# Expert down products with tokens on partitions, and weights applied to each expert's sum

### What does this kernel compute?

```python
x = x + 0.5 * moe0(layernorm(x));  x = x + mamba(layernorm(x));  x = x + 0.5 * moe0(layernorm(x))
x = x + 0.5 * moe1(layernorm(x));  x = x + attn(layernorm(x));   x = x + 0.5 * moe1(layernorm(x))

# moe0: 8 experts, hidden 192.  moe1: 8 experts, hidden 256, and one shared expert of weight 1
comb = top-2 of 8 router logits, softmax over the two, zero elsewhere     # (tokens, 8)
y_e  = (silu(x @ W1[e]) * (x @ W3[e])) @ W2[e]                            # every expert, every token
out  = sum over e of comb[:, e] * y_e   (+ the shared expert in moe1)
```

### What was edited?

A down product now has the activations of 128 tokens as its weights and a 128-column block of W2 as its moving operand, so its sum has tokens on partitions. One step makes one expert's sum for 256 tokens; VectorE then adds it to x with the token's weight as the scalar of each partition ("acc"). Gone are the bf16 parts of the weights, "rt_c", "spread", "cb", "ye" and "yt". The sums use one PSUM bank in the first four calls and three (the scan's two as well) in the last four. The number of late warming steps goes from 7 to 1, the scan's outputs multiplied by GpSimd from every fourth to every third, and PLAN has new numbers for all steps (left out below).

```diff
-WARM_STEPS, LATE_WARM_STEPS, WARM_PRODUCTS = 20, 7, 5
+WARM_STEPS, LATE_WARM_STEPS, WARM_PRODUCTS = 20, 1, 5
...
+def parts_of(layer, e):
     if layer == 1:
-        return k
...
+        return [(e, j, 0, P) for j in range(PAIR)]
+    block = 3 * (e // 2) + e % 2
+    rows = [(0, P), (0, P // 2)] if e % 2 == 0 else [(P // 2, P), (0, P)]
+    return [((block + j) // PAIR, (block + j) % PAIR, a, b) for j, (a, b) in enumerate(rows)]
...
     span, n = divmod(state, STATES)
-    return n % 4 == 1
+    return n % 3 == 1
...
+def out_banks(call):
+    return (0, 1, 2) if call > 3 else (0,)
...
-                elif k == "spread":
-                    pe.wait_ge(comb_copied, s.prep + 1)
...
-                    for j in range(spread_blocks(s.layer, s.k)):
-                        at = selector(s.layer, s.k, j) * P
-                        ins = nc.tensor.matmul(misc[:, j * W:(j + 1) * W], sel[:, at:at + P],
-                                               comb3_t[:, s.prep % 2, :], start=True, stop=True)
...
                 elif k == "down":
...
-                    for j in range(PAIR):
-                        at = ((s.layer * PAIRS[0] + s.k) * PAIR + j) * P
-                        ins = nc.tensor.matmul(y_ps[:, 0:W], w_down[:, at:at + P],
-                                               val[:, s.b % VAL_RING, j, :],
-                                               start=s.first and j == 0, stop=s.last and j == PAIR - 1)
+                    pe.wait_ge(act_done, s.needs + 1)
+                    if s.out_from is not None:
+                        pe.wait_ge(acc_done, s.out_from + 1)
+                    parts = parts_of(s.layer, s.e)
+                    for t in range(TILES):
+                        for i, (pair, j, a, b) in enumerate(parts):
+                            at = ((s.layer * PAIRS[0] + pair) * PAIR + j) * P
+                            slot = all_pairs().index((s.call, pair)) % VAL_RING
+                            ins = nc.tensor.matmul(y_of[s.bank][:, tiles[t]], val[a:b, slot, j, tiles[t]],
+                                                   w_down[a:b, at:at + P],
+                                                   start=i == 0, stop=i == len(parts) - 1)
                     ins.then_inc(down_done, 1)
...
-                elif k == "spread":
...
-                    nc.scalar.activation(spread_w[:, s.buf, 0:blocks, :], two(misc)[:, 0:blocks, :],
-                                         ACT.Copy).then_inc(spread_full, 1)
...
-                elif k == "ye":
...
-                    nc.scalar.activation(y_t[:, :], y_ps[:, 0:W], ACT.Copy).then_inc(y_copied, 1)
...
+                elif k == "acc":
+                    if s.first:
+                        x_wait(dve, s)
+                        dve.wait_ge(comb_ready, s.prep + 1)
                     else:
...
+                        dve.wait_ge(acc_done, s.no)
+                    dve.wait_ge(down_done, s.no + 1)
+                    xs, sums = x_of[s.span], y_of[s.bank]
+                    if (s.layer, s.e) == (1, SHARED_PAIR):
+                        ins = stt(xs, sums[:, 0:W].rearrange("p (t d) -> p t d", t=TILES), 0.5, xs,
+                                  ALU.mult, ALU.add)
+                    else:
+                        for t in range(TILES):
+                            ins = stt(xs[:, t, :], sums[:, t * P:(t + 1) * P],
+                                      comb[:, s.prep % 2, t, s.e:s.e + 1], xs[:, t, :], ALU.mult, ALU.add)
+                    ins.then_inc(acc_done, 1)
...
-                elif k == "cb" and s.by_pool:
-                    v = val[:, s.b % VAL_RING, :, :]
-                    pool.wait_ge(act_done, s.b + 1)
-                    pool.wait_ge(spread_full, s.spread_no)
-                    tt(v, v, spread_of(s), ALU.mult).then_inc(cb_pool, 1)
```

More of the change, by code:

```diff
@@ L29 @@
 SHARED_PAIR = EXPERTS
-PARTS = 3
 REAL, IMAG = DIM // 2 + 1, DIM // 2 - 1
@@ L35 @@
 PAIR_ORDER = (tuple(range(PAIRS[0])), (SHARED_PAIR,) + tuple(range(EXPERTS)))
+EXPERT_ORDER = (tuple(range(EXPERTS)), PAIR_ORDER[1])
 CHUNKS, COL, _at = [], {}, 0
@@ L57 @@
 VAL_RING = 4
-SPREAD_RING = 4
 DECAY_RING, DRIVE_RING, BC_RING = 2, 6, 6
@@ L61, with __init__ @@
 XT_SETS = 4
-WARM_STEPS, LATE_WARM_STEPS, WARM_PRODUCTS = 20, 7, 5
+WARM_STEPS, LATE_WARM_STEPS, WARM_PRODUCTS = 20, 1, 5
 PLAN = {
[29 rows of a table removed]
[L96 to L102, removed]
[6 rows of a table removed]
-        "pairs": (28, 38, 46, 56, 61, 75, 35, 44, 50, 63, 70, 81, 40, 45, 55, 67, 77, 91, 64, 69,
[20 rows of a table removed]
-}
-MIXED = [(e, e + 1) for e in range(0, EXPERTS, 2)]
-def selector(layer, k, block):
[29 rows of a table added]
+        "split": (19, 14, 16, 25, 20, 22, 34, 27, 30, 45, 38, 42, 63, 46, 60, 73, 50, 70, 79, 55,
+        76, 162, 59, 62, 167, 80, 83, 264, 199, 250, 375, 203, 276, 428, 205, 414, 210, 420, 389,
+        443, 471, 475, 485, 488),
+        "setup": (88, 122, 377, 392, 426, 452, 459),
+        "warm": (0, 1, 2, 4, 7, 8, 10, 12, 15, 17, 18, 56, 58, 126, 165, 168, 171, 173, 188, 191),
+        "late_warm": (608,),
+        "pairs": (23, 29, 28, 37, 26, 31, 32, 40, 36, 48, 41, 53, 47, 54, 64, 67, 75, 78, 71, 81,
[13 rows of a table added]
+        "outs": (43, 49, 52, 57, 61, 65, 68, 74, 77, 84, 87, 90, 94, 97, 100, 103, 111, 119, 123,
[7 rows of a table added]
+}
+def parts_of(layer, e):
     if layer == 1:
-        return k
-    row = (k * PAIR + block) * P
-    first, last = row // HID0, (row + P - 1) // HID0
-    return first if first == last else EXPERTS + MIXED.index((first, last))
+        return [(e, j, 0, P) for j in range(PAIR)]
+    block = 3 * (e // 2) + e % 2
+    rows = [(0, P), (0, P // 2)] if e % 2 == 0 else [(P // 2, P), (0, P)]
+    return [((block + j) // PAIR, (block + j) % PAIR, a, b) for j, (a, b) in enumerate(rows)]
 class Step:
-    def __init__(self, kind, span=None, call=None, k=None, b=None, n=None, t=None, layer=None):
+    def __init__(self, kind, span=None, call=None, k=None, b=None, n=None, t=None, layer=None, e=None):
         self.kind, self.span, self.call, self.k, self.b = kind, span, call, k, b
-        self.n, self.t, self.layer = n, t, layer
+        self.n, self.t, self.layer, self.e = n, t, layer, e
 def norm_steps(span):
@@ L161, in prep_steps @@
     return norm_steps(span) + [Step(k, span=span, layer=layer, call=call)
-                               for k in ("rt_a", "rt_b", "rt_c")]
+                               for k in ("rt_a", "rt_b")]
 def mamba_steps(span):
@@ L201, in side_steps @@
     side["late_warm"] = [Step("late", t=j) for j in range(LATE_WARM_STEPS)]
-    side["spread"] = [Step("spread", span=CALLS[c][1], call=c, layer=CALLS[c][0], k=k, b=b)
-                      for b, (c, k) in enumerate(all_pairs()) if spread_blocks(CALLS[c][0], k)]
     return side
@@ L208, in all_pairs @@
     return [(c, k) for c, (layer, _) in enumerate(CALLS) for k in PAIR_ORDER[layer]]
[L211 to L215, removed]
 def pair_steps():
@@ L224, in pair_steps, with out_steps @@
         layer, span = CALLS[c]
[L225 to L228, removed]
+        steps += [Step(kind, span=span, call=c, layer=layer, k=k, b=b) for kind in ("uh", "ug", "ac")]
+    return steps
+def out_steps():
+    steps = []
+    for c, (layer, span) in enumerate(CALLS):
+        for e in EXPERT_ORDER[layer]:
+            steps += [Step(kind, span=span, call=c, layer=layer, e=e) for kind in ("down", "acc")]
+        if c in LAST_CALLS:
+            steps.append(Step("store", span=span, call=c, layer=layer))
     return steps
@@ L237, in engines_of @@
     k = s.kind
-    if k == "cb":
-        return ("pool",) if weighs_on_pool(s.b) else ("dve",)
     if k == "w_split":
@@ L245, in engines_of @@
         return ("pool" if outputs_on_pool(s.span * STATES + s.n) else "dve",) + ("act",) * carries
-    if k == "yt" and s.call in LAST_CALLS:
-        return ("sp", "pe", "dve")
     if k == "m_bcast":
@@ L311 @@
 PARTS_OF = {
-    "uh": ("pe", "act"), "ug": ("pe",), "ac": ("dve",), "down": ("pe",), "ye": ("act",),
-    "yt": ("pe", "dve"), "spread": ("pe", "act"), "warm": ("pe",), "late": ("pe",),
+    "uh": ("pe", "act"), "ug": ("pe",), "ac": ("dve",), "down": ("pe",), "acc": ("dve",), "store": ("sp",),
+    "warm": ("pe",), "late": ("pe",),
     "ln_a": ("dve",), "ln_p": ("pool",), "ln_b": ("dve",), "ln_c": ("pe", "act", "dve"),
-    "rt_a": ("pe", "act", "dve"), "rt_b": ("dve",), "rt_c": ("pe", "act"),
+    "rt_a": ("pe", "act", "dve"), "rt_b": ("dve",),
     "set_w": ("pe", "act", "dve"), "set_b": ("pe", "act"), "set_v": ("dve",),
@@ L331, in program_steps @@
 def program_steps():
-    chains = dict(side_steps(), pairs=pair_steps())
+    chains = dict(side_steps(), pairs=pair_steps(), outs=out_steps())
     steps = []
@@ L388, in split_on_pool @@
     return j > IN_CHUNK
-def weighs_on_pool(b):
-    return True
+def out_banks(call):
+    return (0, 1, 2) if call > 3 else (0,)
 def turn_of(s):
@@ L407, in number @@
     nos, x_by = {}, {}
```

(229 more changed lines are left out.)

### Where does the old version spend its time?

The page is one execution under the profiler, slowest core; times in us unless marked ns, Lnnn a source line. Parts: engine busy times, 40 slices in busy tenths (PEclk is TensorE's granted clock), DMA queues, the critical chain, the costliest instruction groups (busy, mean ns, idle before and its releaser), DMA issues.

```text
span 261.2 us, 4672 instructions; the slowest of 8 cores (257.0 to 261.2 us)
## 1 busy us (share of the span) xinstructions
PE 237.4 (91%) x1487; PEld 193.3 (74%) x1487; DVE 178.8 (68%) x456; ACT 147.0 (56%) x314; POOL 147.6 (57%) x131
## 2 busy tenths in 40 slices
PE   7999999982897667999799999998999999999995
PEld 5898878871563245677459989977999998979983
DVE  2689365996858989999967553555896674956331
ACT  1385659872798677979533634435743349225340
POOL 2127848367778789599811845552246555452562
PEclk9999999998899979999999999999999999999999
DMA  3975510454333333253000000000000000000001
GB/s 67 295 192 184 167 57 5 167 157 177 121 120 113 120 101 104 80 146 97 0 3 0 3 0 0 3 0 4 0 0 4 1 0 3 0 4 0 3 0 40
DMA packets 9512, 16.57 MB, mean 63 GB/s; under 512 B 1288, under 2 KB 2832, under 8 KB 9360
## 3 DMA queue, kind: packets, MB, share of 16 engines
q1 hardware_dynamic: 9488, 16.27, 20.4%
HBM read 15.94 MB, written 0.33 MB: 62 GB/s over the span
## 4 chain that ended last, share of the span: by engine, by line
PE 60%; ACT 12%; issue 8%; DVE 8%; DMA 7%; POOL 3%; SPq 1%; ACTq 0%; POOLq 0%; DVEq 0%
PE y L851 15%; PE flow L767 10%; PE flow L769 9%; PE flow L768 9%; PE m_c L932 4%; DMA bc_sb<-bc_dram 4%; PE misc L826 3%; ACT decay L1134 3%; DMA stage<-split_dram 2%; POOL val L1421 2%; ACT L995 2%; DVE xn L1179 1%; PE misc L806 1%; DVE decay L1315 1%; DVE decay L1320 1%
## 5 line engine op out<-in xcount | busy, mean ns | idle before, releaser
L1421 POOL TENSOR_TENSOR val<-val,spread_w 128x512 f32<-128x512 f32 x56 | 72.2, 1302 | 60.9 <-DVE val L1245 45.1
L767 PE MATMUL flow<-xt_hi,w_hi 128*128 128x256 f32 x240 | 75.6, 315 | 0.9 <-ACT val L1033 0.4
L769 PE MATMUL flow<-xt_hi,w_lo 128*128 128x256 f32 x240 | 67.4, 281 | 0.0
L768 PE MATMUL flow<-xt_lo,w_hi 128*128 128x256 f32 x240 | 67.3, 280 | 0.0
L851 PE MATMUL y<-val,w_down 128*128 128x256 f32 x240 | 60.4, 382 | 0.0
L1245 DVE TENSOR_TENSOR val<-val,flow 128x512 f32<-128x512 f32 x56 | 37.7, 682 | 25.6 <-PE flow L769 20.6
L767 PEld LDWEIGHTS flow<-xt_hi,w_hi 128*128 128x128 f32 x240 | 45.4, 189 | 5.5 <-issue 1.6
L851 PEld LDWEIGHTS y<-val,w_down 128*128 128x128 f32 x240 | 42.0, 190 | 5.3 <-issue 1.0
L768 PEld LDWEIGHTS flow<-xt_lo,w_hi 128*128 128x128 f32 x240 | 45.3, 189 | 0.8 <-issue 0.5
L769 PEld LDWEIGHTS flow<-xt_hi,w_lo 128*128 128x128 f32 x240 | 45.1, 188 | 0.0
L1025 ACT ACTIVATE spread_w<-misc 128x256 f32<-128x256 f32 (+1 forms) x56 | 26.5, 473 | 32.5 <-PE misc L826 32.2
(11 more groups left out here) (159 smaller groups left out, 315.3 us busy)
## 6 DMA issues: line engine op xcount, KB each, us to landing
bc_sb<-bc_dram SPq DMA_DIRECT2D x32, 256.0 KB, 3.5
stage<-split_dram SPq DMA_DIRECT2D x15, 256.0 KB, 5.1
w_down<-down_dram SPq DMA_DIRECT2D x1, 1152.0 KB, 7.8
w_down<-down_dram SPq DMA_DIRECT2D x1, 768.0 KB, 9.8
sel<-sel_dram SPq DMA_DIRECT2D x1, 288.0 KB, 8.2
stage<-split_dram SPq DMA_DIRECT2D x1, 264.0 KB, 5.9
proj<-proj_dram SPq DMA_DIRECT2D x1, 257.5 KB, 5.4
x<-x_dram SPq DMA_DIRECT2D x2, 128.0 KB, 4.6
```

The lines of the kernel that those rows point to most:

```text
L767: nc.tensor.matmul(out, w[0], xs[0], start=True, stop=False)
L768: nc.tensor.matmul(out, w[0], xs[1], start=False, stop=False)
L769: return nc.tensor.matmul(out, w[1], xs[0], start=False, stop=True)
L1421: tt(v, v, spread_of(s), ALU.mult).then_inc(cb_pool, 1)
```

### How fast was the old version?

| what | value |
|---|---|
| time, median of 3 runs | 263.13 us (260.13 to 264.77) |
| the profiled execution's own time | 262.97 us |
| its span, slowest core | 261.2 us (cores 257.0 to 261.2) |
| TensorE busy | 237.4 us, 91% |
| VectorE busy | 178.8 us, 68% |
| ScalarE busy | 147.0 us, 56% |
| GpSimd busy | 147.6 us, 57%, of it the "cb" multiplications 72.2 us |
| chain that ended last | PE 60%, ACT 12%, issue 8%, DVE 8%, DMA 7%, POOL 3% |

### What was predicted before the run?

TensorE was taken to bound the kernel, busy 237 of 261 us. 263 - 7 (its queue) - 2 (tail) + 1 (VectorE's updates) = 255, and perhaps another 1 from idle time: 254 us, range 246 to 263.

### What happened to the run time?

Change in run time: +4.7%.

The change made the kernel slower: 1.047 times the kernel before (95% interval 1.039 to 1.056). The profiled execution took 274.68 us, against 262.97 before. The medians of all the runs (283.93 and 264.61 us) can't be compared, since half of the runs after the change, and fewer before, fell into the slower state that the chip has for any kernel; the ratio is of undisturbed runs.

What follows compares the result with a forecast made beforehand.

Steps and rivals of the forecast that it cites:

- turning is free per column: Down products on TensorE: a down pair takes 0.86 us, four f32 products with 128 moving columns 0.89 us.
- one of them half filled: 7.1 us instead of 5.2, or +7.6 us over four calls: First layer's down products on TensorE: 32 turned products per call instead of 12, two per tile for each expert's 192 rows.
- the sum took 7 from its queue: TensorE's queue: 7 us shorter, after added first-layer products and removed spread products, late warming products and transposes.
- the tail: Kernel's end: the last sum needs no copy and transpose; 2 us less, with POOL's multiplication also off the path.
- the 38 us forecast for all: VectorE's updates of x: 128 of 128 elements at about 0.28 us and four of 256 make 38 us.
- not 28: VectorE's total work: about +28 us on 179, charged as only 1 us of time.
- the way to the other side that the prediction named: Updates delayed behind VectorE's 1.2 us scans; single bank holds TensorE 0.5 us in 34 sums; ends at 270 us; slower 0.11.
- the late warming products as pure cost: TensorE's queue: 30 late warming products removed at 0.109 us each, counted with 80 spread products as 12.0 us.

### Why was the prediction wrong?

**The measured outcome and its cause.** The forecast was 254 us, and the kernel went from about 263 to about 274 us, 1.047 times as long. The main cause is that the turned down products of the first layer alternate between 128 and 64 contraction rows (192 hidden units are one and a half blocks), and each passage costs TensorE, which bounds the kernel, about 0.15 us: the first layer's 256 down records take 51.1 us with 118 passages among them and 32.1 with none (core 1). With the 64-row products padded to 128 rows by zero weights, and 256 KB more of weights to load for it, the kernel took 256.5 us, so the mixture costs about 17.5 us and the rest of the change saved some 6; with the passages reduced from 118 to 64 by reordering the same products it took 265.6 us. In the changed kernel a first-layer step (one expert's sum for 256 tokens, four products of 128 columns) took mostly 1.67 us, a second-layer step of as many columns 0.89 us. The Trainium skill (TensorEngine Tiling (Array Packing), Key Properties) says that changing the tiling mode, not just the tile, drains TensorE; under Available Configurations it lists 64 rows as another mode than 128. The reordered run agrees, with 8 to 9 us gained by 54 changes fewer and none of the products altered.

**Other row counts in the kernel before.** Not every change of row count costs. In the kernel before, bf16 products of 96 rows stood between down products of 128, and four down records took as long behind them as elsewhere (start us, us, what):

```profile
21.26 0.87 PE y L851 x4
22.12 0.22 PE misc L826 x2
22.34 0.86 PE y L851 x4
```

Four f32 records of 8 rows and 256 columns, in the same kernel and at full clock, held the queue for 1.05 us, from 44.14 to 45.19, where four such records of 128 rows took 0.86 or 0.87:

```profile
44.14 1.13 PE L916 MATMUL decay<-dt_lo,wdt 8*128 8x256 f32 x4
45.19 0.38 PE L767 MATMUL flow<-xt_hi,w_hi 128*128 128x256 f32 x1
```

So a row with few contraction rows and a higher price was there to be read before the change.

**Where it failed.** The step that failed is "turning is free per column ... one of them half filled: 7.1 us instead of 5.2, or +7.6 us over four calls". It priced the 64-row product at 0.22 us, from a row whose four products all had 128 rows. The half-filled product was seen, and counted as if only its columns mattered. By itself it does cost no more than a full one (112 ns a record when it follows its like); what the term put at nothing is the passage between 128 and 64 rows. The mixed steps measured 51.1 us over four calls (256 records, 199 ns apart, core 1) instead of 28.4: 23 us in one term of the sum. Put in its place, it turns 254 into 277, where 274 was measured.

**Terms that held.** Turning as such is free: the second layer's steps took 0.89 us, and in the padded kernel all 544 down records together were 63 us of the queue (core 1). Without the mixture the forecast of 254 is 2.5 us from the 256.5 measured, and the kernel is faster than the one before (0.977, interval 0.965 to 0.990), near what the sum said. That the total comes so near is in part luck: TensorE is busy 4.7 us less than before (232.7 against 237.4), where the sum took 7 from its queue, and the tail below gave half its term.

**VectorE.** The 128 narrow updates measured 346 and 344 ns each where about 280 were forecast, but neighbours overlap, so that they were busy for 38.9 us; with the four wide ones that is 40.6, against the 38 us forecast for all. VectorE as a whole rose by 15.5 us and not 28, because other work on it shrank. The normalisation of x (L1179 before, L1110 after) is 3.9 us of that, 11.2 before and 7.3 after; the rest is spread over small groups and wasn't traced to causes. TensorE waited for updates 1.7 us in all. So the way to the other side that the prediction named, the single sum bank holding TensorE for 0.5 us in each of 34 sums (the four calls with one bank have 33), didn't come; the time did end on that side, by a way that it had not named.

**The tail.** Forecast was 2 us less. Before, the last down product was followed by a 0.39 us copy, 0.45 us of transposes and a 0.42 us addition; after, by a 0.35 us update, which is the last step of x. That is about 1 us, or half the forecast.

**The clock.** The prediction took the late warming products as pure cost, 3.3 us to be saved. Without them TensorE idled 1.82 us at 192.8 us, waiting for the normalised x, and then ran at 1.2 GHz for 6.8 us on every core (195.3 to 202.1 us on the slowest). With 20 products put back at that wait the stretch ran at 2.4 GHz and the kernel took 272.5 us, so this is worth 1 to 2 us at most, about what the changed kernel's own runs differ by, and is not the main cause. Other half-clock stretches lie between 35 and 130 us, and they differ from core to core: the slowest core was at half clock for 31 us in all, another for 14, and their spans differ by 2.2 us. Those stretches lie mostly in the scan's part of the kernel, where TensorE also waits for other engines; that this is why they cost so little was not tried. In the padded kernel the mean clock is still 0.975; restoring the late products there was not tried.

### What carries over to other kernels?

Before turning a product, list the contraction rows of every matmul in its new order, not only the columns: products of 128 and 64 rows that alternated cost far more than the rows they saved, while 96 and 128 rows had passed without loss. Padding the short product with zero weights gave back 17.5 us here (274 to 256.5); placing products of one row count side by side, with 64 passages left, gave back 8 to 9. When TensorE is the bound, price a product from a row that has the same rows as well as the same columns, and where no row has them, leave room for it in the range.

### What did the hardware show that was not expected?

- An f32 step of four 128-column products took 0.89 us when all had 128 rows, 1.28 to 1.52 us with two changes between 128 and 64 rows in it and mostly 1.67 us with four. Fewer rows bought nothing: a 64-row weight load took 191 ns, a 128-row one 193, and the third and fourth 64-row record in a row started 112 ns after the one before, as 128-row ones did.
- VectorE's 128x128 normalisation had a mean of 510 ns before the change and 345 after, but it did not become faster: the medians on the same two cores are 344 and 342 ns. In the kernel before, 29 of the 192 on the eight cores took 472 to 1393 ns, and every one of them ran beside a GpSimd instruction of about 1.3 us; after the change none took over 450 ns. The padded kernel, with as little GpSimd work as the changed one, still had 12 of 1270 to 1300 ns, all beside GpSimd, so GpSimd's busy time alone does not tell how many there are; no run controlled which instructions met. From the tile's view, on core 1 before and on core 4 after (duration ns, least/median/greatest):

```profile
L1179 DVE TENSOR_SCALAR xn<-x,moments,rstd x24: 321/344/1392, 5.3 to 232.1; 128x128 f32<-128x128 f32 x24
```

```profile
L1110 DVE TENSOR_SCALAR xn<-x,moments,rstd x24: 332/342/442, 5.4 to 245.8; 128x128 f32<-128x128 f32 x24
```
